# One column of each sixteenth edge group fetched row by row by SyncE instead of gathered by GpSimd, in a two-layer graph network

**Trace summary.** How to read it: one execution, slowest core, us unless ns; L and a number is a source line. 1 busy time by engine, 2 the same in 40 slices (tenths; PEclk the granted TensorE clock), 3 DMA queues, 4 the chain that set the end, 5 groups by cost and what they waited for, 6 DMA issues and landing times. The chain is left out here.

```text
span 3997.4 us, 72426 instructions
## 1 busy us (share of the span) xinstructions
PE 2426.7 (61%) x15199; PEld 2175.7 (54%) x15199; DVE 1818.7 (45%) x8268; ACT 1260.7 (32%) x5312; POOL 2937.2 (73%) x3093
## 2 busy tenths in 40 slices
PE   6676667666766766676644555555555555555555
PEld 6666666566656666666544444444444444444444
DVE  4445444544454445444544444444444444444442
ACT  2333333333333333333332232233233223323321
POOL 4777777777777777777747777777777777777774
PEclk8787887878787877777855565556556555655656
DMA  5333433334333433343322222222222222222221
GB/s 196 103 117 103 128 117 113 103 120 129 109 103 121 129 109 103 121 125 112 106 67 57 59 59 64 59 59 64 58 59 59 64 59 59 64 59 59 59 64 42
DMA packets 189914, 355.73 MB, mean 89 GB/s; under 512 B 65390, under 2 KB 67449, under 8 KB 189512
## 3 DMA queue, kind: packets, MB, share of 16 engines
q0 software_dynamic: 98560, 202.05, 18.0%
q1 hardware_dynamic: 88410, 147.79, 11.3%
q10 hardware_dynamic: 2542, 2.39, 0.2%
HBM read 326.39 MB, written 25.60 MB: 88 GB/s over the span
## 5 line engine op out<-in xcount | busy, mean ns | idle before, releaser
L569 POOL DMA_INDIRECT both_got<-table,both_idx x3080 | 2912.6, 946 | 1005.0 <-issue 914.8
L696 PE MATMUL both_window<-both_hot,both_got 128*128 128x64 f32 x3128 | 689.4, 396 | 884.2 <-issue 367.4
L696 PEld LDWEIGHTS both_window<-both_hot,both_got 128*128 128x128 f32 x3128 | 638.1, 302 | 954.4 <-issue 489.8
L715 DVE TENSOR_TENSOR both_msg<-both_ps_p,both_got 128x512 f32<-128x512 f32 x391 | 269.4, 689 | 769.1 <-DMA both_got<-table,both_idx 301.7
L722 DVE TENSOR_TENSOR sums<-both_window,sums 128x64 f32 x782 | 175.4, 224 | 901.1 <-PE both_window L696 699.2
L696 PE MATMUL both_window<-both_hot,both_msg 128*128 128x64 f32 x3128 | 457.8, 296 | 187.0 <-issue 124.5
L696 PEld LDWEIGHTS both_window<-both_hot,both_msg 128*128 128x128 f32 x3128 | 440.6, 217 | 210.6 <-issue 140.0
L666 ACT ACTIVATE both_msg<-both_msg 128x512 f32<-128x512 f32 x391 | 246.3, 630 | 861.5 <-DVE both_msg L715 861.2
L672 PE MATMUL both_ps_e<-ident,both_ea 128*128 128x128 f32 x1564 | 294.8, 319 | 346.0 <-DMA both_ea<-in_edge_attr 322.6
L679 PE MATMUL both_ps_p<-wm,both_eaT 128*128 128x128 f32 x3128 | 492.7, 310 | 0.0
L633 DVE COPY both_cols_t<-table_t 128x1 f32 x3072 | 368.5, 154 | 245.2 <-issue 242.7
(11 more groups left out here) (134 smaller groups left out, 2026.3 us busy)
## 6 DMA issues: line engine op xcount, KB each, us to landing
both_ea<-in_edge_attr SPq DMA_DIRECT2D x390, 256.0 KB
both_got<-table,both_idx POOLq DMA_INDIRECT x3080, 2.5
xb<-in_x SPq DMA_DIRECT2D x24, 256.0 KB, 6.5
table<-tb SPq DMA_DIRECT2D x24, 256.0 KB, 3.6
both_xb<-in_x SPq DMA_DIRECT2D x24, 256.0 KB
x_dram<-both_x SPq DMA_DIRECT2D x24, 256.0 KB
table<-both_u SPq DMA_DIRECT2D x24, 256.0 KB
both_x<-x_dram SPq DMA_DIRECT2D x24, 256.0 KB
```

What stands on the lines that cost most here:

```text
L569: pool.indirect_dma_start(out=got[:, s, j, :], out_offset=None, in_=table, in_offset=bass.IndirectOffsetOnAxis(ap=idx[:, s, j:j + 1], axis ...
L696: last = pe.matmul(win_sum[k % 2], rows, hot[:, k % 4, j, :], start=(j == 0), stop=(j == J - 1))
L715: dve.tensor_tensor(msg[:, k % 4], ps_p[k % 2][:], got[:, s], ALU.add).then_inc(add_ok, 1)
```

**Starting point.**

| | before |
|---|---|
| median of 3 runs | 3996.18 us (3994.49 to 3996.57) |
| profiled execution, own time | 3998.98 us |
| profiled execution, span | 3997.4 us |
| GpSimd (POOL) busy | 2937.2 us, 73% |
| TensorE (PE) busy | 2426.7 us, 61% |
| VectorE (DVE) busy | 1818.7 us, 45% |
| ScalarE (ACT) busy | 1260.7 us, 32% |
| queue q0 (software, the gathers) | 98560 packets, 202.05 MB, 18.0% of 16 DMA engines |
| queue q1 (hardware, from SyncE) | 88410 packets, 147.79 MB, 11.3% |
| mean granted TensorE clock | 0.693 |

**Computes.**

```python
# layer 0
msg = relu(concatenate([x[src], edge_attr]) @ W_msg + b_msg)      # one row per edge
mean = segment_sum(msg, dst) / maximum(counts, 1)
h = layer_norm(concatenate([x, mean]) @ W_upd + b_upd) * gamma + beta
x = _layernorm(x + relu(h + x))
# layer 1
h = gelu(layer_norm(x, ln1_g, ln1_b)) @ W_conv
agg = segment_sum(h[src] * dinv[src] * dinv[dst], dst)            # with self loops
f = gelu(gelu(layer_norm(x + agg + b_conv) @ W1 + b1) @ W2 + b2)
x = _layernorm(x + x + f)
```

**Change tried.** Groups 31, 47, ..., 383 (`has_single`: the last of each sixteen, without the first) lose the gather of column 0 in both layers. SyncE sends that column's 128 rows as 128 transfers of one row each, eight in each of sixteen steps, into the fixed buffer `single`; ScalarE copies the buffer into the slot. The node numbers of all 24 sixteenth groups are loaded into `xs_sp` once, in layer 0. The four semaphores `single_in` are counted up in turn by the rows; `single_ok` tells ScalarE that all 128 rows are there, `single_put` tells SyncE that the buffer may be overwritten.

```diff
+SP_ROWS = P // PACE
+EARLY = 3
...
+        xs_sp = sb("xs_sp", [1, OWN_GROUPS, P], I32)
...
+            def has_single(k):
+                return by_sp and k % PACE == PACE - 1 and 1 <= k // PACE < OWN_GROUPS
             def columns(k):
-                return J - COLS if is_own(k) else J
+                return J - (COLS if is_own(k) else 0) - (1 if has_single(k) else 0)
...
-                for j in range(columns(k)):
+                for j in range(first_column(k), first_column(k) + columns(k)):
                     pool.indirect_dma_start(
...
+            def load_numbers(i, k):
+                if layer == 0 and not is_loop(i) and k == 4:
+                    numbers = src[0:OWN_GROUPS * PACE * GROUP].rearrange(
+                        "(a m g p j) -> g j a m p", a=1, g=PACE, p=P, j=J)[PACE - 1]
+                    with nc.allow_non_contiguous_dma("the indices of single columns"):
+                        sp.dma_start(xs_sp[:], numbers[0]).then_inc(numbers_in, 16)
+            def fetch_single(i, k):
+                if not is_loop(i) and not 1 <= k // PACE < OWN_GROUPS:
+                    return
+                m, first = own_group(i, k), SP_ROWS * (k % PACE)
+                if layer == 0 and not is_loop(i) and k == PACE:
+                    sp.wait_ge(numbers_in, 16)
+                at = xs_sp[0:1, bass.ds(m, 1), first:first + SP_ROWS].rearrange("a m r -> a (m r)")
+                nodes = nc.values_load_multi_w_load_instructions(
+                    at, engines=[sp.engine], min_val=0, max_val=N - 1,
+                    skip_runtime_bounds_check_because="the indices are those of nodes")[1]
+                if first == 0 and (is_loop(i) or k >= 2 * PACE):
+                    sp.wait_ge(single_put, m - 1)
+                for r, node in enumerate(nodes):
+                    sp.dma_start(single[first + r:first + r + 1, :], table[bass.ds(node, 1), :]).then_inc(single_in[r % 4], 16)
+                if k % PACE == PACE - 1:
+                    for r in range(4):
+                        sp.wait_ge(single_in[r], m * (16 * P // 4))
+                    sp.sem_inc(single_ok, 1)
+            def put_single(i, k):
+                if not has_single(k):
+                    return
+                act.wait_ge(single_ok, own_group(i, k))
+                after(act, turn_act, got_used, se.done(i, k - SLOTS))
+                act.copy(got[:, k % SLOTS, 0, :], single[:]).then_inc(single_put, 1)
...
             def segment(i, k):
...
+                    if has_single(k):
+                        pe.wait_ge(single_put, own_group(i, k))
...
             def add(i, k):
                 dve.wait_ge(got_in[s], landed(i, k))
+                if has_single(k):
+                    dve.wait_ge(single_put, own_group(i, k))
...
+            if by_sp:
+                stages["sp"] = stages["sp"] + [(0, load_numbers), (-EARLY, fetch_single)]
+                stages["act"] = [(-2, put_single)] + stages["act"]
```

More of the change, by code:

```diff
@@ L502, in build, with edge_stages @@
             sem.join()
-        def edge_stages(layer, ph, sem, se, win_at, own=None):
+        def edge_stages(layer, ph, sem, se, win_at, own=None, by_sp=False):
             L = sem.name
@@ L542, in is_own @@
                 return own is not None and k % PACE == PACE - 1 and k < OWN_GROUPS * PACE
+            if by_sp:
+                single = sb(L + "single", [P, D], F32, ph)
+                single_in, single_ok, single_put = [sem(f"single_in{r}") for r in range(4)], sem("single_ok"), sem("single_put")
+                numbers_in = sem("numbers_in")
+            def has_single(k):
+                return by_sp and k % PACE == PACE - 1 and 1 <= k // PACE < OWN_GROUPS
             def columns(k):
-                return J - COLS if is_own(k) else J
+                return J - (COLS if is_own(k) else 0) - (1 if has_single(k) else 0)
             def landed(i, k):
@@ L559, in own_group, with first_column @@
                 return i + k // PACE
+            def first_column(k):
+                return 1 if has_single(k) else 0
             def gather(i, k):
@@ L1219, in together @@
                 stages, gathers_end, flushed, counted, seg_ok, first_columns = edge_stages(
-                    layer, ph, sem, se, win_at, own)
+                    layer, ph, sem, se, win_at, own, True)
                 def summed(eng, turn, i, k):
```

**Effect.** Change in run time: +6.9%.

The change made the kernel slower: 4268.35 us (median of 4 runs, 4265.79 to 4278.36) against 3995.34 us before in the same session, a ratio of 1.0688 (95% interval 1.0672 to 1.0704). The forecast was 3942 us.

A forecast was written before the change was run, and what follows sets the result against it. GpSimd's gathers were taken to bound both layers: 46 fewer at 1.25 us take 57.5 us off 3996.2, giving 3938.7 us; 3 us added for the strided load and waits make 3942 us, range 3932 to 4005 us.

The forecast's parts named there:

- The gain: GpSimd, both layers: 46 gathers fewer at 1.25 us each take 57.5 us off the path that sets the end.
- The price of a row: SyncE: a one-row transfer with its register work costs at or below 0.5 us, as each of four edge loads.
- So the rows fit: SyncE, per sixteen groups: at most 64 us of rows plus about 8 us of register loads, against 78.8 us.
- SyncE's idle time: SyncE's waits, 1607.9 us in layer 1 and 780.5 us for edge buffers in layer 0, leave room for rows.
- Both hide behind the lead of seven slots: Edge loads delayed a few us and ScalarE's waits for last rows hide behind seven of eight gather slots, 35 us.
- The other side: SyncE sets the pace at 0.7 us per row, about 4450 us; break-even near 0.62 us; chance of slower 0.20.

**Why the prediction was wrong.**

**The main cause of the loss.** In layer 0 SyncE, not GpSimd, sets the pace after the change. Each step costs it 4.71 us without a pause (a 0.69 us register load, eight rows in 3.15 us, an edge load of 0.36 us, and gaps), 75.4 us in sixteen. Three transfers of the node work (1.8 us), a gap of 4.9 us once a round that the profile explains by no wait, and three waits (6.0 us for VectorE's x1 ahead of its store, 3.7 us for the row buffer, 1.2 us for the last rows to land) bring a round of sixteen steps to 93.8 us, where GpSimd needs 78.7. The edge loads stand in the same program, so the edge rows come late, TensorE, VectorE and ScalarE follow, and GpSimd waits for its indices. Moving the 391 edge loads to ScalarE, with all rows left on SyncE, gave 3941.05 us; sending half of the rows in layer 0 gave 3938.99 us. Each takes away the whole loss.

**The gain: right.** The forecast was that 46 gathers fewer at 1.25 us give 57.5 us while GpSimd is the limit. The kernel with the edge loads on ScalarE came in 56.4 us under the kernel before (3997.41 - 3941.05), and the change in layer 1 alone, 23 gathers, in 31.6 us.

**The price of a row: right, as a bound.** Forecast was at most 0.5 us with its register work. It is 0.41 us from row to row: with half of the rows left out 4 take 1.50 us, and 8 take 3.15. The transfer itself is 0.228 us of that. The Trainium skill (DMA: Bandwidth & Descriptors, section "Issuing engines are not separate DMA queues") says that initiating on several engines saves only sequencer time, "which is usually small relative to the DMA itself". For one edge load the trace agrees: 0.36 us of issue, 2.9 us in the median until TensorE could start. For the rows the issue is not small: 128 of them keep SyncE busy for 50 us of a round. And more was gained than issue time: issuing the edge loads from ScalarE took about 9 us a round off SyncE (16 x 0.56), but the kernel gained 327 us, 4268 less 3941, or 14 us in each of the 23 rounds, as SyncE's rows and waits no longer held up the edge loads.

**"So the rows fit": the step that failed.** The sum was 64 + 8 = 72 us against 78.8. It left out the work that SyncE already had, sixteen edge loads of about 0.56 us with their gap (9 us) and three node transfers (1.8 us), and it put the sixteen register loads at 8 us where the part of a step beside the rows and the edge load, 4.71 - 3.15 - 0.56 = 1.0 us, makes 16. The load alone takes 0.689 us. The Trainium skill (DMA: Bandwidth & Descriptors, section "Latency and other measured facts") gives about 0.6 us as the floor of such a load; with eight numbers the trace stays above it, but with four numbers, in the run with half of the rows, the load took 0.465 us, and the measurement decides. With 50 us of rows (16 x 3.15), 16, 9 and 1.8 the work is 77 us, where 72 were forecast, and the gap of 4.9 us once a round makes it 82. Before any wait SyncE needs more than the 78.7 us that GpSimd needs.

**SyncE's idle time was read as free.** The waits of before, 1607.9 us in layer 1 and 780.5 us for edge buffers in layer 0, were taken as room. A further 585.6 and 365.3 us in layer 0 were waits for VectorE's results ahead of the stores of x1 and u: points that SyncE can't pass before VectorE is done, however early it comes. Before, it won its lead back by sending four edge loads in 2.00 us; with eight rows between two loads that takes four steps of 4.71 us. Moving the two stores to ScalarE gave 4107.18 us: 161 us less, some 28 of them by the stores' own issue (1.2 us in each of 23 rounds), the rest by the waits. 166 us stayed.

**"Both hide behind the lead of seven slots": wrong.** The prediction let the late edge loads and ScalarE's waits for the last rows vanish in the lead of the gather buffers. A lead of 35 us pays for one delay. Here every round is some 16 us too long (94.7 against 78.7), and the lead is used up in the third.

**The other side was named, with the wrong threshold.** The prediction said that SyncE would set the pace if a row cost 0.7 us, with break-even near 0.62. It sets the pace at 0.41 us, and in layer 0 alone, where it also sends the edge loads: with the rows in layer 1 alone the kernel took 3965.85 us, less than before. With its other work in layer 0 counted, 78.7 - 16 - 9 - 1.8 - 4.9 = 47 us are left for 128 rows, 0.37 us each where the eight took 0.39, and less with the waits. The chance of 0.20 for slower was too low for a sum so nearly full.

**What did not happen.** The gathers were not slowed: 945 ns each, 946 before. Nor did the rows' traffic delay the edge loads once they were issued: in 198 waits of TensorE for edges between 400 and 2000 us after the change it started 2.6 to 4.1 us behind the issue, 2.9 us in the median; before, the shortest behind a single load was 2.8 us. And TensorE, whose granted clock fell from 0.80 to 0.74 in layer 0, did not hold SyncE up by its edge buffers: SyncE waited for none of them between 400 and 2000 us, where it had waited 628.0 us before. How much the lower clock adds to the 6.0 us wait for x1 no run shows.

What stays open is the gap of 4.9 us in SyncE's program once a round in layer 0. The profile names no wait for it. The queue that loads instructions moved three packets in each of two such gaps; that it is the turn of a loop with 128 unrolled transfers is a reading, not shown.

**What to carry to other kernels.**

When work is moved to an engine that only issues transfers, write down its whole program for one round, old work included, and compare that with the round of the engine that sets the pace; its idle time is no measure of room where it waits at fixed points for others. An issuing engine that feeds the pipeline must not stand behind bulk work in its own program: here it was enough to let another engine issue the 391 loads that the others wait for. A lead of buffers hides a delay that comes once, never a round that is too long.

**What the runs showed of the hardware.**

- A one-row transfer of 512 bytes at an address from a register costs SyncE 0.41 us in a row of eight, of which the transfer's own issue is 0.228 us. The issue of an edge load of 256 KB takes 0.36 us: 512 times the bytes, 1.6 times as long.
- Loading eight numbers into registers takes 0.689 us, four 0.465 us. The part of a step beside rows and edge load was 1.0 us with eight and 2.84 - 1.50 - 0.56 = 0.8 us with four.
- With all rows on SyncE and the edge loads on ScalarE the DMA engines' share rose to 0.42 in layer 0, and the gathers kept their pace of 641 in 800 us: the 2944 small transfers of that layer did not disturb them.
- TensorE's granted clock in layer 0 fell from 0.80 to 0.74 when SyncE held the pace, and was 0.80 again with the edge loads on ScalarE: it came back with the pace.
